# One tiny exponential behind the feed-forward's gelus in ScalarE's order, in a two-layer perceiver stack

## The diff under test

A new step `exp_table` stands behind `ff_gelu1` and ahead of `unit_probs` of unit 0 in ScalarE's `slot`. It takes the exponential of 0 (scale 0.0) of one column of a constant, 128 x 1, into a tile of its own, `exp_ready`, which nothing reads. It waits for nothing and signals nothing.

```diff
+    exp_ready = sb("exp_ready", [P, 1])
...
+            def exp_table(t):
+                A(exp_ready[:], const["row"][:], ACT.Exp, scale=0.0)
+
...
                 at(s + 1, ff_in_T)
                 at(s + 1, ff_gelu0)
                 at(s + 1, ff_gelu1)
+                at(s, exp_table)
                 at(s, unit_probs, 0, 0)
```

## The program it belongs to

```python
# layer 0: cross attention (1 head), causal self attention, then
x = x + _L0_ffn_ref(_layernorm(x))      # h = gelu(quant(x) @ quant(w1).T), exact gelu; quant(h) @ quant(w2).T
# layer 1: cross attention on the context, 16 heads of 16
scores = jnp.einsum('bshd,bthd->bhst', qh, kh) / jnp.sqrt(16)
attn = jax.nn.softmax(scores, axis=-1)  # exp(score - row maximum) / sum
x = x + _L1_xattn_ref(...)
x = x + _L1_attn_ref(...)               # local self attention, window of 5 keys
x = x + _L1_ffn_ref(...)                # top 2 of 8 experts, gelu
```

## Baseline

| | us |
|---|---|
| median of 3 runs | 1451.43 (1447.78 to 1453.56) |
| the profiled execution's own time | 1451.86 |
| its span, first to last instruction | 1449.9 |
| ACT_TABLE_LOADs at L1399: 32 x 1283 ns | 41.1 |
| ACT_TABLE_LOADs at L1427: 31 x 1283 ns | 39.8 |
| ScalarE idle ahead of the loads at L1427, 30 of them behind the row maximum | 16.7 |
| busy in the span: PE, PEld, DVE, ACT, POOL | 96%, 82%, 61%, 58%, 44% |

### Its profile

How to read it: one execution, slowest core, us unless ns; L and a number is a source line. 1 busy time by engine, 2 the same in 40 slices (tenths; PEclk the granted TensorE clock), 3 DMA queues, 4 the chain that set the end, 5 groups by cost and what they waited for, 6 DMA issues and landing times. The chain is left out here.

```text
span 1449.9 us, 51464 instructions
## 1 busy us (share of the span) xinstructions
PE 1391.6 (96%) x19614; PEld 1186.6 (82%) x19647; DVE 891.2 (61%) x3143; ACT 834.8 (58%) x2399; POOL 641.1 (44%) x1195
## 2 busy tenths in 40 slices
PE   8789999999999999999999988999999999999996
PEld 6467787878877778788778767899999999999996
DVE  5668889889999999999899885333111111111111
ACT  1588888888888888888888886331111111111110
POOL 2233444444445445455454453366544444444442
PEclk9899999999999999999999998999999999999999
DMA  9323433433333333333332233666666666666662
GB/s 334 140 71 95 124 97 109 118 94 113 107 108 119 99 104 115 97 112 108 108 112 87 64 129 116 211 181 180 171 181 177 197 177 184 179 181 179 182 183 60
DMA packets 91181, 199.49 MB, mean 138 GB/s; under 512 B 13568, under 2 KB 48128, under 8 KB 79840
## 3 DMA queue, kind: packets, MB, share of 16 engines
q1 hardware_dynamic: 72304, 174.68, 37.8%
q0 software_dynamic: 15680, 18.69, 7.2%
q10 hardware_dynamic: 2992, 3.28, 0.7%
HBM read 178.58 MB, written 18.29 MB: 136 GB/s over the span
## 5 line engine op out<-in xcount | busy, mean ns | idle before, releaser
L2172 ACT ACTIVATE heT<-ps 128x512 f32<-128x512 f32 x142 | 84.7, 597 | 412.0 <-PE ps L2094 392.4
L2094 PEld LDWEIGHTS ps<-xeT,w_block 128*128 128x128 f32 x2272 | 264.8, 192 | 3.6 <-issue 0.2
L2094 PE MATMUL ps<-xeT,w_block 128*128 128x128 f32 x2272 | 266.2, 275 | 0.0
L1427 ACT ACTIVATE x_prob<-ps,x_nmax 128x257 f32<-128x257 f32 x512 | 237.6, 474 | 45.7 <-DVE x_nmax L1792 40.6
L2081 PE MATMUL ps<-contexts,heT 128*128 x1136 | 257.6, 379 | 1.6 <-DVE ye L1979 1.6
L2081 PEld LDWEIGHTS ps<-contexts,heT 128*128 128x128 f32 x1136 | 210.1, 190 | 27.6 <-issue 1.9
L1792 DVE TENSOR_REDUCE x_nmax<-ps 128x2 f32<-128x514 f32 x256 | 169.0, 681 | 19.6 <-PE ps L1245 19.4
L1253 PE MATMUL ps<-constants,x_prob 128*128 128x128 f32 x1024 | 153.1, 283 | 10.4 <-ACT x_prob L1427 9.0
L1978 DVE COPY to_ix<-places 128x1 uint32 x71 | 10.9, 154 | 231.9 <-PE ps L2081 228.3
L1431 ACT ACTIVATE x_probT<-ps 128x512 f32<-128x512 f32 x256 | 148.0, 633 | 5.3 <-PE ps L1253 5.2
L1253 PEld LDWEIGHTS ps<-constants,x_prob 128*128 128x128 f32 x1024 | 115.3, 143 | 29.1 <-ACT x_prob L1427 20.4
(11 more groups left out here) (286 smaller groups left out, 2933.3 us busy)
## 6 DMA issues: line engine op xcount, KB each, us to landing
w_block<-in_m_w SPq DMA_DIRECT2D x71, 1024.0 KB
contexts<-in_cT SPq DMA_DIRECT2D x112, 257.0 KB
contexts<-in_cn SPq DMA_DIRECT2D x112, 256.0 KB
contexts<-in_m_w SPq DMA_DIRECT2D x8, 1024.0 KB
contexts<-in_cT SPq DMA_DIRECT2D x4, 1028.0 KB
xin<-in_x SPq DMA_DIRECT2D x32, 128.0 KB, 2.1
lastq<-in_lastq SPq DMA_DIRECT2D x32, 128.0 KB, 2.3
contexts<-in_cn SPq DMA_DIRECT2D x4, 1024.0 KB
```

Of the source, the lines that this page charges most:

```text
L1427: A(p1[u % 2][:, r, :], ps[:, r, 0:KEYS], ACT.Exp, bias=nmax1[u % 2][:, r:r + 1], accum_out=rsum1[u % 2][:, r:r + 1]).then_inc(e1_ok.handl ...
L2094: t = mm(ps[:, half, at:at + P], w1[b][:, k, f * P:(f + 1) * P], xeT[b][:, k, :], start=k == 0, stop=k == H - 1)
L2172: A(heT[b][:, half * FK // 2:(half + 1) * FK // 2, :].rearrange("p k t -> p (k t)"), ps[:, half, :], ACT.Gelu).then_inc(heT_ok.handle, 1)
```

## Expected

A chain passing between engines, with the table load behind VectorE's row maximum on it, sets the slot. Gains of 5.4 + 5.1 - 0.1 = 10.4 us from the profiled 1451.86, adjusted to the median, gave 1441.0 us; range 1437 to 1447.

## On the chip

The kernel now needs 0.58% less time.

| | us | ratio to before, with its interval |
|---|---|---|
| before, median of 9 runs | 1451.08 (1447.78 to 1455.07) | |
| changed, median of 9 runs | 1443.51 (1438.83 to 1445.96) | 0.9942 [0.9926, 0.9959] |
| the same pair once more: before 1451.57 | changed 1441.17 (1436.36 to 1444.87) | 0.9925 [0.9904, 0.9947] |

The changed kernel is faster by 0.58%, and by 0.75% when it was measured again. Its profiled execution, 1438.83 us with a span of 1436.9, was the fastest of the nine; the profiled pair differs by 13.0 us, more than the medians do (7.6 and 10.4). So what a single slot gives is read from the traces, and what the whole gives from the medians.

The account below looks back on a forecast made before the run.

Parts of the forecast that it names:

- The load starts 0.02 us behind the gelu: ScalarE's table load, freed of its waits, starts right behind the second gelu; 0.02 us remain of the 0.557 idle.
- The slower rival: On ScalarE, the load can't start sooner and the tiny exponential comes on top: 1454.2 to 1458.2 us; chance 0.05.
- The tiny exponential costs 0.09 us: On ScalarE, the first x_prob follows the tiny exponential's start within 0.09 us; 0.22 at the dearest.
- the mark of 0.1: Wrong if more than 0.1 us lies between the start of the tiny exponential and the first x_prob on ScalarE.
- 0.447 us in each slot without a scatter: The 12 slots without GpSimd's routing scatter gain the load's wait less 0.02 and 0.09: 12 x 0.447 = 5.4 us.
- The rival by which something else sets the slot: TensorE is full, gains are lost at other waits, or the chain bypasses these exponentials: 1448 to 1451 us; chance 0.10.
- VectorE's wait at the masking step shrinks by some 0.4: VectorE's waits on self_val at L811, 17.1 us in all, 0.63 in the slot shown, shrink by some 0.4 each.
- The scaling's end stands 2.23 us behind x_lastv's start: VectorE's L1755 ends 2.22 to 2.24 us behind GpSimd's x_lastv start, so ends earlier only as x_lastv does.
- 13 scatter slots give 0.39, five give nothing: 5.1 us: Of 18 scatter slots, 13 have idle time ahead of x_lastv, giving 0.39 each; five follow the scatter almost at once.
- The sum: Over the whole kernel: 5.4 + 5.1 - 0.1 (first tile's load, which had no wait) = 10.4 us gained.

Follow-up runs that it names:

- The second experiment: The changed kernel with four tiny exponentials, each into its own column, in place of one: 1444.44 us, 0.9962 against the kernel before.
- The fourth experiment: The changed kernel with the tiny exponential only in slots without a scatter (14 of 32 tiles): 1446.62 us, 0.9968 against the kernel before.
- the sixth experiment: GpSimd's two bias sums moved behind the routing's rstd: 1433.66 us, 0.9892 in the changed kernel; 1446.67 us, 0.9966 in the kernel before.
- The fifth experiment: The changed kernel with the tiny exponential only in the 18 slots with a scatter: 1444.58 us, 0.9951 against the kernel before.
- the two halves: The changed kernel with the tiny exponential only in slots without a scatter (1446.62 us), and only in those with one (1444.58 us); before 1451.57.
- the scatter's place: The changed kernel with GpSimd's routing scatter moved from ahead of unit 0's x_lastv to behind the routing's rstd: 1440.09 us, 0.9929.

## Review

### Why the prediction was right, step by step

The forecast of 1441.0 us was right in sign and mechanism. The median lies 2.5 us above it, inside the range of 1437 to 1447; the second measurement lies 0.2 above. That this one is so close is partly luck: the two medians are 2.3 us apart, and single executions spread over 7 to 9 us.

- *The load starts 0.02 us behind the gelu.* Right: 0.017 to 0.019 us in every slot that was read, and the next activation starts 0.011 to 0.012 behind the load. The slower rival needed a pause there. The Trainium skill, "ScalarE: Activation LUTs", section "What ACT_TABLE_LOAD costs", puts a drain of about 1380 ns beside the load's 1283; no run here shows it, and from the gelu's end to the next activation it is 1.31 us in each of these switches. The measurement decides against the skill's figure. What the switch costs besides is an overlap: the second gelu starts 560.77 + 0.69 - 561.36 = 0.10 us before the first ends, and a load doesn't. Against an activation that follows directly, a switch costs 1.41 us.
- *The tiny exponential costs 0.09 us.* Right in the sum, wrong in the sign that was named for it: from its start to the first x_prob it is 563.46 - 563.35 = 0.11 us, over the mark of 0.1. But the first exponential then lasts 0.46 in place of 0.48 us. From the load's end to the fourth accumulator's end it is 573.45 - 571.50 = 1.95 before and 565.38 - 563.33 = 2.05 after, and in nanoseconds, as medians over the slots, 1947 and 2040, a difference of 0.093 us. The second experiment gives 0.093 for one more. A start-to-start distance is no price where the neighbour changes its length too.
- *0.447 us in each slot without a scatter.* Right: regular ones went from 26.07 to 25.63 us, 0.44, as in the rows of the first one above. The fourth experiment gives 0.41 a slot by medians. The rival by which something else sets the slot falls with it.
- *VectorE's wait at the masking step shrinks by some 0.4.* Right: 0.63 to 0.17 in the slot shown, and 17.1 to 3.6 us in all, or 18.6 to 6.0 with the waits that are named "issue". TensorE's wait for the second exponential went from 20.4 to 14.0 us.
- *The scaling's end stands 2.23 us behind x_lastv's start.* Right in three more slots, as long as GpSimd's order stays (in the sixth experiment it is 1.71 in regular slots), also where the scaling is stretched further: 566.49 + 1.28 - 565.53 = 2.24 above, and in two late slots the rows of VectorE and GpSimd are

```profile
410.23 1.72 DVE L1760 TENSOR_SCALAR ffn_hidden<-ffn_hidden,ffn_qscale 128x1024 f32<-128x1024 f32 x1
409.72 0.31 POOL L1557 TENSOR_TENSOR x_lastv<-contexts,x_prob 128x64 f32<-128x64 f32 x1
...
826.74 1.83 DVE L1760 TENSOR_SCALAR ffn_hidden<-ffn_hidden,ffn_qscale 128x1024 f32<-128x1024 f32 x1
826.35 0.31 POOL L1557 TENSOR_TENSOR x_lastv<-contexts,x_prob 128x64 f32<-128x64 f32 x1
```

  410.23 + 1.72 - 409.72 = 2.23 and 826.74 + 1.83 - 826.35 = 2.22.
- *13 scatter slots give 0.39, five give nothing: 5.1 us.* Right in mechanism and near in size, but one of the five was misread. In the kernel before, GpSimd is idle for 0.54 us ahead of x_lastv in that slot too, but the trace names another releaser than "issue":

```profile
784.04 0.29 POOL L1552 TENSOR_TENSOR x_lastv<-contexts,x_prob 128x64 f32<-128x64 f32 x1 [0.54 <-ACT x_prob L1427]
```

  So 14 slots have such an idle time and four have 0.02 to 0.13 us; the sum would be some 0.4 us more. The idle time ahead of x_lastv went as said. That a stretched scaling is paid in full shows in two slots of the changed kernel: those that start at 405.10 and 509.56 are 26.12 and 25.95 us long, 0.46 and 0.29 more than the 25.66 of regular slots with a scatter, and their scaling lasts 1.72 and 1.55 us, 0.46 and 0.29 more than 1.26. The fifth experiment measured 7.0 us for the 18, with an interval of 4.5 to 9.7 (0.0031 and 0.0067 of 1451.57). That holds 5.1 and excludes that these slots give nothing, but it can't tell whether the five give nothing or as much as the others.
- *The sum.* 10.4 us were forecast; 7.6 and 10.4 came by medians, 13.0 in the profiled pair, and 12.0 as the two halves' sum. The profiled pair's slots got shorter by 0.42 us in the mean, where 0.36 was forecast.

What stays open are the irregular slots. Of the 17 with a scatter, ten are over 0.1 us longer than the regular ones before (26.2 to 27.5 us) and twelve after (25.8 to 26.9), at other tiles in each execution, and some without a scatter are, too. The two slots just named are two of the twelve. In others TensorE stands idle without a named releaser:

```profile
789.92 0.24 PE L1265 MATMUL ps<-contexts,x_probT 128*32 128x16 f32 x3 [0.48 <-issue]
```

Executions of the kernel before differ by 7 to 9 us, those of the changed one by as much, so that effects under 3 us, as that of the scatter's place, can't be told from nothing. The trace has a candidate for TensorE's idle times. DMA queue q8 carries packets of the kind "instruction", 16 KB each, every 6.4 us in these slots (the median), but sometimes only after 9 to 11 us. In the row above TensorE goes on at 789.92, 1.40 us behind the end of such a packet, which came 11.3 us after the one ahead of it. The changed kernel's trace has eight of these idle times over 0.15 us between 121 and 848 us, 3.6 us in all, and in the twelve traces of this document, between the same tiles, there are 99; every one ends 1.25 to 1.60 us behind the end of such a packet. So it looks as if TensorE waited there for its instructions. No run changes this, so it is not shown, and neither is whether it makes up the difference between executions.

### What to carry to other kernels

A table load can inherit waits of the activation that it was put in front of; where an engine's order changes tables ahead of a wait, a tiny activation of the next table in front of that wait moves the 1.28 us load into the idle time, for 0.09 us. What it gives is the wait that the load no longer makes, here 0.56 us less 0.02 and 0.09, and not the load's 1.28. Count the gain at what waits behind the last activation (here VectorE's masking step), and look whether a queue that does not move, like the scatter's, then becomes the later one. Where two engines stretch each other's instructions, moving one of them helps only by what the next instruction in line doesn't lose again: here 0.10 of 0.52 us.

### What the runs showed of the hardware

- A table load between a gelu and an exponential takes 1.28 us, with 0.02 in front and 0.01 behind. The 0.10 us by which two activations overlap is lost besides; no drain is seen.
- VectorE's scaling and GpSimd's sums stretch each other, and the order of their starts decides who is stretched. Where GpSimd's sums run first, the scaling takes 1.26 to 1.83 us; where the scaling starts 0.08 us ahead of the sum, it takes 0.74 and the sum 1.25 in place of 0.74. The Trainium skill, "SBUF — State Buffer", section "SBUF: two separate sides", describes a port pair that these two engines share: a VectorE instruction in a 2-port mode, or one with two inputs in SBUF, or GpSimd's, whichever starts first, holds it for its whole instruction, and the other is blocked. The order of starts in these rows agrees with it; no run here shows the port itself.
